# Normalising stage laid out by channel, with the reciprocal root from a logarithm and an exponential on ScalarE

## The diff under test

Pixels are no longer on the partitions during the normalisation; channels are. A step is two image rows' worth of pixels (512 columns), and there are 128 steps.

- `x` comes eight rows per transfer (1 MB, partition = row and block of 16 pixels), two buffers, 32 transfers.
- PE transposes first (four blocks into one PSUM bank). DVE applies the group norm while it copies out of PSUM, with scale and shift now one number per partition (`gn_col`), and writes the columns in the later stages' order (`by_j`).
- The mean over channels is taken away by a matmul with `centre` (identity minus 1/128); ACT squares the result; a second matmul with `mean_w` gives the variance, in every partition.
- ACT takes the logarithm of variance plus epsilon and then the exponential of -0.5 times it. The table that holds both functions is loaded once, ahead of the loop.
- DVE multiplies centred value, gamma and reciprocal root into the stored tile; POOL adds beta; SP stores it.
- The bias of four steps is made at a time, by four matmuls side by side in four groups of 32 columns of the array, with `wbn` (minus `wb`, padded to 32 columns) as weights. ACT copies it out, SP stores it to DRAM (`negated_bias`), and behind the loop 16 transfers bring it back in `nbias`'s layout, where DVE adds the mask.
- The variance has one PSUM bank, `no_vp`; `no_yc` has four, `no_zp` two.

`rows` issues step i on every engine; an operation marked `i - 6` handles the columns that were transposed six steps earlier.

The core of the diff, in `stats_stage` and `norm_stage` (the removed body of `norm_stage` is cut; it is printed above):

```diff
@@ -232,9 +237,11 @@
-            dve.tensor_tensor(me[:, 1, :], me[:, 1, :], mv[:, :, 1], ALU.add).then_inc(me_ready, 1)
+            ch.step(dve.tensor_tensor(me[:, 1, :], me[:, 1, :], mv[:, :, 1], ALU.add))
+            dve.tensor_copy(by_c[:, :, :, :], me[:, :, :].unsqueeze(3).to_broadcast([P, 2, G, GC])).then_inc(me_ready, 1)
             dve.wait_ge(sum_ready, 1)
-            ch.step(dve.tensor_copy(tot[:, :, :], ps[:, :, :]))
+            ch.step(dve.tensor_copy(tot[:, :, 0:G], ps[:, :, :]))
+            ch.step(dve.tensor_copy(tot[:, :, G], pc[:, :]))
...
+            ch.link(dve.tensor_copy(b["gn_col"][:, 0:1], rs[:, 0, G:G + 1]))
+            ch.link(dve.tensor_scalar(b["gn_col"][:, 1:2], rs[:, 1, G:G + 1], -1.0, None, ALU.mult))
...
+            for a in range(2):
+                last = nc.tensor.matmul(pc[:, a:a + 1], by_c[:, a].rearrange("p g c -> p (g c)"), b["mean_w"][:, 0:1],
+                                        start=True, stop=True)
...
+            def load(i, u):
+                k = u // GROUP % 2
+                sp.dma_start(xt[k][:, :, :].rearrange("p j c -> p (j c)"), xv[ds(i * (RP * WB), P), :]).then_inc(loaded[k], 16)
+
+            def store(i, u):
+                hold(sp, z_ready, i + 1, sp_passed)
+                sp.dma_start(d["znt"][:, ds(i * W, W)], zt[u % RING][:, :]).then_inc(stored[u % RING], 16)
...
+            of = d["bias"].rearrange("h (b t m k) -> t m b h k", t=WT, m=BW // WT, k=N)
+            for j in range(WT):
+                for m in range(BW // WT):
+                    sp.dma_start(b["nbias"][m * WB:(m + 1) * WB, j, :, :], of[j, m]).then_inc(bias_in, 16)
...
+            def variance(i, u):
+                pe.wait_ge(sq_ready, i + 1)
+                if u >= 1:
+                    pe.wait_ge(log_ready, i)
+                nc.tensor.matmul(vp[:, :], b["mean_w"][:, :], sq[u % 2][:, :], start=True, stop=True).then_inc(v_done, 1)
+
+            def bias(i, u, m):
+
+                pe.wait_ge(z_ready, i + 1)
+                if u >= GROUP:
+                    pe.wait_ge(b_read, group(u, m))
+                for g in range(GROUP):
+                    last = nc.tensor.matmul(bp[g * 32:(g + 1) * 32, :], b["wbn"][:, :], zt[(u - (GROUP - 1) + g) % RING][:, :],
+                                            start=True, stop=True, tile_position=(0, g * 32))
+                last.then_inc(b_done, 1)
+
+            def step(i, u, m):
+                if within(i, u, 0):
+                    transposes(i, u, m)
+                if within(i, u, 5):
+                    centre(i - 5, u - 5)
+                if within(i, u, 6):
+                    variance(i - 6, u - 6)
+                if within(i, u, 9) and (u - 9) % GROUP == GROUP - 1:
+                    bias(i - 9, u - 9, m)
...
+            def reciprocal_std(i, u):
+                act.wait_ge(v_done, i + 1)
+                if u >= 2:
+                    act.wait_ge(z_made, i - 1)
+                act.activation(rstd[u % 2][:, :], vp[:, :], ACT.Ln, bias=eps[:, 0:1]).then_inc(log_ready, 1)
+                act.wait_ge(log_ready, i + 1)
+                act.activation(rstd[u % 2][:, :], rstd[u % 2][:, :], ACT.Exp, scale=-0.5).then_inc(r_ready, 1)
+
+            act.preload_act_table_set("natural_log_exp_and_others")
+            act.wait_ge(eps_ready, 1)
+
+            def step(i, u, m):
+                if within(i, u, 6):
+                    reciprocal_std(i - 6, u - 6)
+                if within(i, u, 5):
+                    square(i - 5, u - 5)
+                if within(i, u, 10) and (u - 10) % GROUP == GROUP - 1:
+                    copy_bias(u - 10, m)
...
+            def affine(i, u):
+                if u >= RING and u % GROUP == 0:
+                    hold(dve, c_done, i - GROUP, dve_passed)
+                dve.wait_ge(t_done, i + 1)
+                by_j = y[u // GROUP % 2][:, :, u % GROUP * JS:(u % GROUP + 1) * JS, :].rearrange("c r j b -> c j r b")
+                dve.tensor_scalar(by_j, zp[u % 2][:, :].rearrange("c (j r b) -> c j r b", j=JS, b=WB), b["gn_col"][:, 0:1],
+                                  b["gn_col"][:, 1:2], ALU.mult, ALU.add).then_inc(y_ready, 1)
+
+            def normalise(i, u, m):
+                if u >= RING:
+                    dve.wait_ge(stored[u % RING], (i - u % RING) * (16 // RING))
+                    if u % GROUP == 0:
+                        dve.wait_ge(b_done, group(u, m) - 1)
+                dve.wait_ge(r_ready, i + 1)
+                dve.scalar_tensor_tensor(zt[u % RING][:, :], yc[u % YC][:, :], b["gamma"][:, 0:1], rstd[u % 2][:, :],
+                                         ALU.mult, ALU.mult).then_inc(z_made, 1)
...
+            def shift(i, u):
+                hold(pool, z_made, i + 1, pool_passed)
+                pool.tensor_scalar(zt[u % RING][:, :], zt[u % RING][:, :], b["beta"][:, 0:1], None, ALU.add).then_inc(z_ready, 1)
```

More of the change, by code:

```diff
@@ L261, in norm_stage @@
 def norm_stage(nc, d, b):
-    RQ = 4
-    T = RQ * WT
-    NQ = N // RQ
-    TD = 5
-    RING = 4
-    xv = [d["x"][0].rearrange("r (b t m) c -> t r m b c", t=WT, m=BW // WT)[t] for t in range(WT)]
+    RP = 2
+    W = RP * N
+    NS = N // RP
+    RING = 8
+    YC = 4
+    GROUP = 4
+    RS = GROUP * RP
+    JS = BW // GROUP
+    xv = d["x"][0].rearrange("r (b j) c -> (r b) (j c)", j=BW)
     with ExitStack() as ctx:
@@ new lines, in norm_stage, with rows @@
+        b_done, b_read, bias_in, neg_ready = sem("no_b"), sem("no_bread"), sem("no_biasin"), sem("no_neg")
+        eps_ready, log_ready = sem("no_eps"), sem("no_log")
+        sp_passed, pool_passed, dve_passed = sem("no_spp"), sem("no_poolp"), sem("no_dvep")
+        block = ctx.enter_context(nc.Block())
+        def rows(eng, step):
+            lead = 3 * RING
+            turns = (NS - RING - lead) // RING
+            for i in range(lead):
+                step(i, i, 0)
+            with eng.Fori(0, turns) as m:
+                for u in range(RING):
+                    step(m * RING + (lead + u), lead + u, m)
+            for i in range(lead + turns * RING, NS + 12):
+                step(i, i, 0)
@@ L377, in _, with group, within @@
+        def group(u, m):
+            return m * (RING // GROUP) + u // GROUP
+        def within(i, u, back):
+            return u >= back and (not isinstance(i, int) or i - back < NS)
         @block.sync
         def _(sp):
[L379 to L387 removed]
@@ new lines, in _ @@
+            for i in range(0, RING, GROUP):
+                load(i, i)
+            def step(i, u, m):
+                if u % GROUP == GROUP - 1 and (not isinstance(i, int) or i + RING < NS):
+                    hold(sp, t_done, i + 1, sp_passed)
+                    load(i + (RING - GROUP + 1), u + RING - GROUP + 1)
+                if within(i, u, 7):
+                    store(i - 7, u - 7)
+                if within(i, u, 11) and (u - 11) % GROUP == GROUP - 1:
+                    store_bias(i - 11, u - 11, m)
@@ new lines, in _, with transposes, centre @@
+        def _(pe):
+            def transposes(i, u, m):
+                if u % GROUP == 0:
+                    pe.wait_ge(loaded[u // GROUP % 2], m * 16 + u // RING * 16 + 16)
+                if u >= 2:
+                    pe.wait_ge(y_ready, i - 1)
+                for t in range(JS):
+                    last = nc.tensor.transpose(zp[u % 2][:, t * P:(t + 1) * P], xt[u // GROUP % 2][:, u % GROUP * JS + t, :],
+                                               b["ident"][:, :])
+                last.then_inc(t_done, 1)
+            def centre(i, u):
+                if u % GROUP == 0:
+                    pe.wait_ge(y_ready, i + GROUP)
+                if u >= YC:
+                    pe.wait_ge(z_made, i - (YC - 1))
+                two = y[u // GROUP % 2][:, u % GROUP * RP:(u % GROUP + 1) * RP].rearrange("c r j b -> c (r j b)")
+                nc.tensor.matmul(yc[u % YC][:, :], b["centre"][:, :], two, start=True, stop=True).then_inc(c_done, 1)
+            def variance(i, u):
[7 more added lines that the diff above has]
+                    pe.wait_ge(b_read, group(u, m))
+                for g in range(GROUP):
+                    last = nc.tensor.matmul(bp[g * 32:(g + 1) * 32, :], b["wbn"][:, :], zt[(u - (GROUP - 1) + g) % RING][:, :],
[10 more added lines that the diff above has]
+                    bias(i - 9, u - 9, m)
+            rows(pe, step)
@@ L425, in _ @@
+            dve.memset(eps[:, :], LN_EPS).then_inc(eps_ready, 1)
+            rows(dve, step)
             dve.tensor_scalar(negm[:, :].rearrange("p (t m b) -> p t m b", t=WT, b=WB),
@@ new lines, in _, with step @@
+            dve.wait_ge(neg_ready, 1)
+            dve.wait_ge(bias_in, BW * 16)
+            for j in range(WT):
+                dve.tensor_tensor(b["nbias"][:, j, :, :], b["nbias"][:, j, :, :], bcast_rows(negm[:, :], HEADS), ALU.add)
+        @block.gpsimd
+        def _(pool):
+            def shift(i, u):
+                hold(pool, z_made, i + 1, pool_passed)
```

(5 more changed lines are left out.)

250 lines of the change are left out of this document (63 added, 187 removed).

## What the kernel has to compute

```
def _gn(v, G=32, eps=1e-5):            # over all pixels and the 4 channels of a group
    g = v.reshape(B_, H_, W_, G, C_ // G)
    m = jnp.mean(g, axis=(1, 2, 4), keepdims=True)
    s = jnp.var(g, axis=(1, 2, 4), keepdims=True)
    return ((g - m) / jnp.sqrt(s + eps)).reshape(v.shape)
...
def _layer_norm(x, gamma, beta):       # per pixel, over its 128 channels
    mu = jnp.mean(x, axis=-1, keepdims=True)
    var = jnp.var(x, axis=-1, keepdims=True)
    return (x - mu) * jax.lax.rsqrt(var + EPS) * gamma + beta
...
zn = _layer_norm(z, ln_gamma, ln_beta)             # z = _gn(x)
bias = zn @ Wb                                     # (pixel, head), turned to (head, i, k)
bias = bias + NEG * (~single_mask)[:, None, None, :].astype(bias.dtype)
```

## Where the time went without the edit

| what | value |
|---|---|
| time, median of 3 runs (all) | 3801.49 us (3802.2, 3783.63, 3801.49) |
| the profiled execution's own time | 3794.79 us, of which 3792.7 us lie between the first and last instruction (its span) |
| setup and statistics | 0 to 134.2 us of the span |
| normalising | 134.2 to 637.0 us |
| attention | 637 to 2405 us |
| corner, convolution, output | 2405 to 3792 us |

### Its profile

How to read it: one execution, slowest core, us unless ns; L and a number is a source line. 1 busy time by engine, 2 the same in 40 slices (tenths; PEclk the granted TensorE clock), 3 DMA queues, 4 the chain that set the end, 5 groups by cost and what they waited for, 6 DMA issues and landing times. The chain is left out here.

```text
span 3792.7 us, 100190 instructions
## 1 busy us (share of the span) xinstructions
PE 2936.9 (77%) x28695; PEld 2557.8 (67%) x28695; DVE 2563.5 (68%) x8195; ACT 2191.5 (58%) x5951; POOL 1844.4 (49%) x1899
## 2 busy tenths in 40 slices
PE   0266767999999999999999999307989898935565
PEld 0266666777777777777777777206989898934554
DVE  6899996888888888888888888485545454412222
ACT  0133333888888888888888888303555555522222
POOL 0377773444444444444444444226656665303444
PEclk9999999999999999999999999758999999968899
DMA  7344442333333333333333333328484848356654
GB/s 291 142 149 146 141 138 78 71 76 77 77 77 76 77 76 77 77 77 77 76 76 76 77 76 78 100 55 151 123 158 134 167 134 159 95 218 247 247 191 183
DMA packets 660342, 457.27 MB, mean 121 GB/s; under 512 B 312231, under 2 KB 591034, under 8 KB 652843
## 3 DMA queue, kind: packets, MB, share of 16 engines
q1 hardware_dynamic: 644062, 354.44, 36.9%
q10 hardware_dynamic: 16128, 100.67, 6.9%
HBM read 271.28 MB, written 170.15 MB: 116 GB/s over the span
## 5 line engine op out<-in xcount | busy, mean ns | idle before, releaser
L843 ACT ACTIVATE at_p<-at_p,at_top 128x256 f32<-128x256 f32 x2048 | 1018.3, 499 | 257.1 <-DVE at_top L756 226.5
L756 DVE CUSTOM_DVE_ANT_0 at_p<-at_s,nbias 128x256 f32<-128x256 f32 x2048 | 751.4, 414 | 276.4 <-issue 147.7
L1193 PE MATMUL cv_cp<-cv_tk,cv_xc 128*128 128x96 f16 (+1 forms) x4608 | 691.5, 259 | 114.9 <-issue 55.5
L1193 PEld LDWEIGHTS cv_cp<-cv_tk,cv_xc 128*128 128x128 f16 x4608 | 549.4, 157 | 117.9 <-issue 110.0
L1193 PE MATMUL cv_cp<-cv_tk,cv_xl 128*128 128x36 f16 (+1 forms) x4608 | 622.5, 220 | 5.1 <-issue 5.1
L886 POOL TENSOR_TENSOR at_rb<-at_rec,half 128x256 f32<-128x256 f32 x256 | 158.4, 619 | 895.4 <-DVE at_rec L771 895.4
L1193 PEld LDWEIGHTS cv_cp<-cv_tk,cv_xl 128*128 128x128 f16 x4608 | 564.9, 154 | 9.2 <-issue 6.3
L676 PE MATMUL at_ptp<-ident,at_p 128*128 128x128 f32 x4096 | 531.5, 273 | 1.9 <-ACT at_pt L851 1.3
L676 PEld LDWEIGHTS at_ptp<-ident,at_p 128*128 128x128 f32 x4096 | 470.7, 141 | 29.4 <-ACT at_p L843 2.6
L1169 POOL TENSOR_TENSOR cv_raw<-cv_raw,mean 128x1024 f32<-128x1024 f32 x80 | 244.6, 3058 | 356.9 <-DMA cv_raw<-x_halo 356.9
L843 ACT ACTIVATION_READ_ACCUMULATOR at_p<-at_p,at_top 128x1 f32 x2048 | 385.7, 188 | 0.0
(11 more groups left out here) (148 smaller groups left out, 6253.0 us busy)
## 6 DMA issues: line engine op xcount, KB each, us to landing
cv_raw<-x_halo SPq DMA_DIRECT2D x80, 512.0 KB, 6.1
st_x<-in_x_dram SPq DMA_DIRECT2D x8, 4096.0 KB, 12.2
no_x<-in_x_dram SPq DMA_DIRECT2D x512, 64.0 KB
zn_transposed<-no_z ACTq DMA_DIRECT2D x64, 512.0 KB, 3.2
at_znt<-zn_transposed SPq DMA_DIRECT2D x256, 128.0 KB, 2.2
at_x<-in_x_dram SPq DMA_DIRECT2D x512, 64.0 KB
x_rows<-at_x SPq DMA_DIRECT2D x512, 64.0 KB
x_halo<-at_x SPq DMA_DIRECT2D x512, 64.0 KB
```

What stands on the lines that cost most here:

```text
L756: last = dve.tensor_tensor_reduce(out=probs[u % 2][:, h, j, :], in0=s_ps[h][:, j, :], in1=b["nbias"][:, j, h, :], scale=1.0, scalar=3.0e38 ...
L843: last = act.activation(row, row, ACT.Exp, scale=-1.0, bias=top[u % 2][:, j, h:h + 1], accum_out=tot[u % 2][:, j, h:h + 1])
L1193: last = nc.tensor.matmul(to, blocks, taps, start=last is None, stop=(high == 1 and arow == 2 and side == 1))
```

## On the chip

The kernel now needs 2.3% less time.

The changed kernel takes 3706.95 us (median of 4 runs, 3705.77 to 3709.30) against 3798.97 us for the kernel before (median of 4, 3783.63 to 3802.20): a ratio of 0.977, with a 95% interval of 0.974 to 0.980. The forecast was 3740, so the sign holds and the size was under-rated: 92 us came off where some 60 were expected. One execution each of two kernels further down took far longer than the others of the same kernel (4337 us, the profiled one with the tensor declared last, and 6513 us with 128 increments); medians, ratios and stretches leave them out, but for the stops of the former.

What follows compares the result with a forecast made beforehand. No engine filled the old normalising stage; a DVE-POOL ring of 7.43 us per round did. A new PE-ACT ring of 3.17 us over 127 steps plus both ends saves 55.0 us: 3740, range 3700 to 3800, likeliest case 3714 to 3779.

Steps and rivals of the forecast that it cites:

- the ring: Normalising stage: variance matmul, logarithm, exponential and square alternate between PE and ACT without overlap, 3.14 us, period 3.17 with bias groups.
- TensorE's level: New normalising stage: PE runs at 2.4 GHz, reached during the start-up after six transposing steps at the lower level.
- TensorE's own work: PE per step: two matmuls 1.76 us, four transposes 0.43, bias share 0.27, sum 2.46, the next limit.
- What stands behind the last logarithm: Stage's end: exponential, DVE, POOL, bias, stores, sixteen loads back, two additions and barrier, 26.8 us.
- What lies beside the ring: Normalising stage: DVE 1.4 us per step, POOL 1.29, SP 1.4, loads and ACT's bias copy, all hidden.
- The sum: Whole kernel: stage ends at 582.0 instead of 637.0; 55.0 us off the profiled 3794.8 gives 3739.8.
- the fill: Stage's start: data at 141.6, six transposing steps to 146.3, first logarithm at 152.6.
- 1: Normalising stage: TensorE stays at 1.2 GHz, 4.92 us a step, PE the bound, 3962 us; chance 0.06.
- 2: Normalising stage: four bias matmuls run one behind another, group 3.52 us, period 3.78, 3817 us; chance 0.05.
- 3: Normalising stage: same order of events, each hand-over dearer, period 3.45 to 3.6, 3775 to 3794 us; chance 0.08.
- 4: ACT in the normalising stage: logarithm and exponential reload their table every step, 326 us more, 4065; chance 0.01.
- Rival 5: Normalising stage: period shorter than 3.0, PE draining sooner or ACT overlapping more, below 3714 us; chance 0.06.

## Review

### Why the prediction came out as it did

- **What bounds, and the ring**: held. The terms of the sum were 0.69, 0.63, 0.58 and 1.11 and measure 0.69, 0.63, 0.58 and 1.12, the hand-overs 0.03 to 0.05. That the exponential's 0.63, taken between rows of 0.58 and 0.69, came out to the digit is luck. The one term that missed was that the square waits for the exponential's end: it starts 0.09 before it, 3.14 became 3.05. The bias groups add 0.05 a step where 0.03 was worked out, and the 12 steps whose cause is open 0.01. Period 3.11 for 3.17, 7 us over 127 steps.
- **TensorE's level**: the level was right and the moment late. Sixteen transposes of the first four steps ran at the 1.2 GHz level (140.80 to 144.47, eight loads in 1.57 us and eight in 1.41), the next four loads took 0.42, the 2.4 GHz level, against six whole steps in the forecast. The durations tell this; the granted clock reads 1.00 from 140.70 to 144.90 as well. With x landing 0.8 us sooner, the first logarithm came at 149.27 and not at 152.6: 3.3 us.
- **TensorE's own work**, 2.46 us a step, was hidden in the changed kernel, and the version with the square ahead measures it as 2.45.
- **What stands behind the last logarithm** was mis-sized, 26.8 for 21.2. The last bias stores took 2.6 us from the copy's end to the first load back where 5.7 were taken, sixteen loads issue in 7.37 (0.46 each) where the earlier trace rows gave 0.62 each, and they land 2.0 us after the last one where 3.2 was taken from a larger transfer; the bias group, after 4.06 us of idle time and at the lower level (1.94 for 1.4), POOL and the hand-overs on the way to the last copy, for which the sum had none, took some 1.3 back.
- **What lies beside the ring**: all hidden, as said, with two sizes wrong. POOL's addition with one input takes 1.57 us,

```profile
L499 POOL TENSOR_SCALAR no_z<-no_z,beta 128x512 f32<-128x512 f32 x128 | 200.4, 1565 | 338.7 <-DVE no_z L476 338.7
```

  where 1.29 was taken from the two-input group of the earlier trace rows, and DVE's two instructions 0.80 and 0.75 for 0.69.
- **The sum**: the period (7.1), the fill (3.3) and what stands behind the last logarithm (5.6) were all taken too long, 16.0 us together, so the stage ends at 566.0 and not at 582.0. The last step of the sum failed otherwise: it took the stage's gain as the kernel's. By the stage alone, 71.1 us, the profiled time would have been 3723.7; the measured 3705.8 has 18 us more, 14.6 of them in the convolution. 11.6 of those are the four stops at the inner loop's jump, whose length follows the place of the code, as the runs with 62 and 190 increments show. The remaining 3 of the convolution and the 2.5 of the output are less than what profiles differ by whose convolution and output code is the same and at the same place (738.3 to 748.0 and 405.1 to 411.3), and are not explained. The result, 3707, lies in the range but outside the likeliest case's own 3714 to 3779; the stage alone would have left it inside. That the new code puts the loop at a better place is luck, for which the prediction had no term.
- **Rivals**: 1 and 2 fell by the rows above (loads of 0.42 for four, a bias group of 1.07), 3 by the hand-overs, 4 by the single table load at 135.96, ahead of the loop. Rival 5 was a period below 3.0; the time below 3714 came without one.

### What to carry to other kernels

When a stage is full on no engine, write its ring down as one sum; then look for an instruction of it that could be issued earlier on its engine: moving the square alone took the changed kernel from 3707 to 3621 us. A cost that a change does not explain should be looked for stretch by stretch, with loops that nobody edited included, and tested by moving their code.

### What the runs showed of the hardware

- An unrolled loop's jump back cost TensorE 2.6 to 3.3 us at some places of its code and 5.7 to 6.9 at others, four times a run; the length of code that runs some 2400 us earlier decided which.
- An increment of a semaphore takes TensorE's queue about 0.15 us, so filler is not free: the idle time ahead of the first transposes is 12.2 us with 62 and 22.3 with 128, 10.1 for 66 more.
- Table loads of ScalarE, 1.28 us each, hide where the engine would wait anyway: two in a step lengthened it by 1.38 us.
- The strided write out of PSUM was free on VectorE: 0.80 us in either order.
